# Landmark attention: the negated row maxima as three bfloat16 parts instead of one float32 row

## What was changed

The maxima (f32, L1804 and L1847) are split by VectorE in four dependent small operations into three bfloat16 parts that stand side by side in the 32 columns of a quad. The transposes read and write bfloat16, the copies keep bfloat16, and the accumulating matmuls contract 6 rows (kernel 3) or 12 rows (kernel 1) of bfloat16 with a bfloat16 matrix of ones, where they contracted 2 or 4 rows of f32. In ORDER the step nm3T moves behind the inverse step (1, 9). Constants are cleared, made and loaded to match (left out here, as are the declarations of semaphores).

```diff
-             (("nm3T",), 1), (("inv", 1, 9), 0), (("kc",), 1), (("post",), -1), (("inv", 0, 10), 0),
+             (("inv", 1, 9), 0), (("nm3T",), 1), (("kc",), 1), (("post",), -1), (("inv", 0, 10), 0),
...
-        nm3, nm3T = sb("neg_max3", [128, QUADS, 32]), sb("neg_max3T", [128, 2, 128])
-        nm1, nm1T = sb("neg_max1", [128, tiles, QUADS, 32]), sb("neg_max1T", [128, SEQ])
+        nm3, rest3 = sb("neg_max3", [128, QUADS, 2]), sb("neg_max3_rest", [128, QUADS, 2])
+        nm1, rest1 = sb("neg_max1", [128, tiles, QUADS, 4]), sb("neg_max1_rest", [128, tiles, QUADS, 4])
+        parts3, nm3T = sb("neg_max3_parts", [128, QUADS, 32], BF16), sb("neg_max3T", [128, 2, 128], BF16)
+        parts1, nm1T = sb("neg_max1_parts", [128, tiles, QUADS, 32], BF16), sb("neg_max1T", [128, SEQ], BF16)
+        ones16 = sb("ones16", [128, 128], BF16)
+        split3, split1 = sem("split3_step"), sem("split1_step")
-                            wait(pe, max3_done, n + 1)
-                            ins = pe.transpose(out[:, 0:128], nm3[:, :, :].rearrange("p r x -> p (r x)"), core.ident[:, :])
+                            wait(pe, split3, 4 * n + 4)
+                            ins = pe.transpose(out.bitcast(BF16)[:, 0:128], parts3[:, :, :].rearrange("p r x -> p (r x)"),
+                                               core.ident16[:, :])
-                                    rows = slice(32 * r, 32 * r + 2)
-                                    ins = pe.matmul(Q[:, r, t * SEQ:t * SEQ + SEQ], ones[rows, :], nm3T[rows, :, :],
+                                    rows = slice(32 * r, 32 * r + 6)
+                                    ins = pe.matmul(Q[:, r, t * SEQ:t * SEQ + SEQ], ones16[rows, :], nm3T[rows, :, :],
-                            wait(pe, max1_done, n + 1)
+                            wait(pe, split1, 4 * n + 4)
-                                ins = pe.transpose(out[:, t * 128:t * 128 + 128],
-                                                   nm1[:, t, :, :].rearrange("p r x -> p (r x)"), core.ident[:, :])
+                                ins = pe.transpose(out.bitcast(BF16)[:, t * 128:t * 128 + 128],
+                                                   parts1[:, t, :, :].rearrange("p r x -> p (r x)"), core.ident16[:, :])
-                                    rows = slice(32 * r, 32 * r + 4)
+                                    rows = slice(32 * r, 32 * r + 12)
-                            copy(to, src[:, 0:SEQ]).then_inc(BR.by["act"], 1)
+                            copy(to, (src.bitcast(BF16) if kind == "nm1T" else src)[:, 0:SEQ]).then_inc(BR.by["act"], 1)
+                def split(n, step, whole, rest, part):
+
+                    c = Chain(dve, step, n, 4)
+                    c.link(dve.tensor_copy(part(0), whole))
+                    c.link(dve.tensor_tensor(rest, whole, part(0), ALU.subtract))
+                    c.link(dve.tensor_copy(part(1), rest))
+                    c.last(dve.tensor_tensor(part(2), rest, part(1), ALU.subtract))
+
-                                ins = dve.tensor_reduce(nm3[:, 2 * h:2 * h + 2, 0:2],
+                                ins = dve.tensor_reduce(nm3[:, 2 * h:2 * h + 2, :],
-                            dve.sem_inc(max3_done, 1)
+                            split(n, split3, nm3[:, :, :], rest3[:, :, :], lambda q: parts3[:, :, 2 * q:2 * q + 2])
-                            dve.tensor_tensor(nm3T[:, :, :], matrix(src[:, 0:128], 2), over(W("pair_rows")[:, :], 128), ALU.mult)\
+                            dve.tensor_tensor(nm3T[:, :, :], matrix(src.bitcast(BF16)[:, 0:128], 2), over(W("pair_rows")[:, :], 128), ALU.mult)\
-                                ins = dve.tensor_reduce(nm1[:, t, :, 0:4],
+                                ins = dve.tensor_reduce(nm1[:, t, :, :],
-                            dve.sem_inc(max1_done, 1)
+                            by_quad = lambda a: a[:, :, :, :].rearrange("p t r x -> p (t r) x")
+                            split(n, split1, by_quad(nm1), by_quad(rest1), lambda q: by_quad(parts1)[:, :, 4 * q:4 * q + 4])
-    w["L1a_pair_rows"] = (own[:, None] == np.arange(2)).astype(f)
+    w["L1a_pair_rows"] = ((own[:, None] < 6) & (own[:, None] % 2 == np.arange(2))).astype(f)
-    w["L1a_head_rows"] = (own[:, None, None] == head).astype(f)
+    w["L1a_head_rows"] = ((own[:, None, None] < 12) & (own[:, None, None] % 4 == head)).astype(f)
```

More of the change, by code:

```diff
@@ L1470, in landmark_attention @@
                   {("S2",): ("P2",), ("S3",): ("max3",), ("S1",): ("max1",), ("S3T",): ("exp3", 1), ("S1T",): ("exp1", 1)})
-        of = lambda key, n: B[BR.slot(key, n)]
+        of = lambda key, n: B[BR.slot(key, n)][:, :]
         gx = [G[g][:, 0:4 * WIDE].rearrange("p (q f) -> p q f", q=4) for g in range(2)]
@@ L1479, in landmark_attention @@
         den_done, invd_done, inv3_done, w_done = sem("den_done"), sem("invd_done"), sem("inv3_done"), sem("w_done")
-        max3_done, max1_done, exp3_done, exp1_done = sem("max3_done"), sem("max1_done"), sem("exp3_done"), sem("exp1_done")
+        exp3_done, exp1_done = sem("exp3_done"), sem("exp1_done")
         max3_part, max1_part = sem("max3_part"), sem("max1_part")
+        split3, split1 = sem("split3_step"), sem("split1_step")
         rsum_done, att_done, cleared, filled = sem("rsum_done"), sem("att_done"), sem("cleared"), sem("constants_filled")
@@ L1932, in _ @@
                 norms.rstd_carried(pool, 2)
-                pool.memset(nm3[:, :, :], 0.0)
+                pool.memset(parts3[:, :, :], 0.0)
+                pool.memset(ones16[:, :], 1.0)
                 pool.memset(vx[:, :, HEADS:HEADS + 3, 0:HD], 0.0)
-                pool.memset(nm1[:, :, :, :], 0.0)
+                pool.memset(parts1[:, :, :, :], 0.0)
                 pool.memset(z6x[:, :, :], 0.0).then_inc(cleared, 1)
@@ L2023, in lay_out @@
     return w
-CONVERTED = {"L0f_gate": F32, "L0f_up": F32, "L0f_down": F32, "L1f_select": BF16, "L2f_select": BF16}
+CONVERTED = {"L0f_gate": F32, "L0f_up": F32, "L0f_down": F32, "L1a_head_rows": BF16, "L1f_select": BF16, "L2f_select": BF16}
 class Weights:
```

## What the kernel has to compute

```python
qkv = (x @ w_qkv)                       # q, k, v per head
Q = Q / HD ** 0.5
Q_l = mean of Q over the tokens of each of 64 landmarks;  K_l the same of K
kernel1 = softmax(Q   @ K_l.T)          # 256 x 64 per head
kernel2 = softmax(Q_l @ K_l.T)          # 64 x 64
kernel3 = softmax(Q_l @ K.T)            # 64 x 256
for _ in range(6):                      # V -> inverse of kernel2
    KV = K @ V
    V = 0.25 * V @ (13 * I - KV @ (15 * I - KV @ (7 * I - KV)))
SV = (kernel1 @ V) @ (kernel3 @ v)
out = SV @ w_proj
```

## Where the time went without the edit

| what | value |
|---|---|
| measured, three runs | 2346.35, 2354.05, 2353.12 us; median 2353.12 us |
| profiled execution | 2352.59 us; span in the records 2350.6 us; mean granted clock 0.959 |
| busy share of the span | PE 92%, PE weight load 55%, DVE 59%, ACT 47%, POOL 30% |
| PE clock in the 40 slices | 9 tenths or more in all but three slices |
| DVE second combine of one unit (L1761, 128x256 f32) | 446 ns mean in the stretch from 400 to 1000 us |
| matmul of 128 x 512, f32 (L363) and bf16 (L370), in that stretch | 597 and 383 ns mean; f32 leaves two records for each matmul of the source, bf16 one |
| matmuls that add the maxima (L1575 and L1616) | 374 ns mean of one, x160 and x176 records in that stretch |

### One profiled run, no edit

The page is one execution under the profiler, slowest core; times in us unless marked ns, Lnnn a source line. Parts: engine busy times, 40 slices in busy tenths (PEclk is TensorE's granted clock), DMA queues, the critical chain, the costliest instruction groups (busy, mean ns, idle before and its releaser), DMA issues. The chain is left out here.

```text
span 2350.6 us, 47803 instructions
## 1 busy us (share of the span) xinstructions
PE 2151.4 (92%) x18404; PEld 1291.1 (55%) x18404; DVE 1391.1 (59%) x3738; ACT 1094.6 (47%) x1779; POOL 707.6 (30%) x1411
## 2 busy tenths in 40 slices
PE   6786999999997999997899969999969999899998
PEld 4533777777775444443566644444436666444443
DVE  6964566666665555553788856777648888212111
ACT  3432455455553444442477753333316777433332
POOL 2233233333332001001567630010135775201000
PEclk9997999999998999998799989999978999999999
DMA  2001000000000000001433300000023333000000
GB/s 64 1 8 51 3 3 3 3 3 3 3 3 16 1 0 1 0 0 50 117 103 100 110 27 0 1 1 1 1 83 111 101 103 94 2 5 9 5 9 9
DMA packets 55765, 70.94 MB, mean 30 GB/s; under 512 B 8258, under 2 KB 43394, under 8 KB 55010
## 3 DMA queue, kind: packets, MB, share of 16 engines
q1 hardware_dynamic: 54708, 66.68, 9.7%
q0 software_dynamic: 832, 1.21, 0.2%
HBM read 52.88 MB, written 14.68 MB: 29 GB/s over the span
## 5 line engine op out<-in xcount | busy, mean ns | idle before, releaser
L1294 DVE TENSOR_REDUCE L3a_neg_max<-L3a_R 128x4 f32<-128x1024 f32 x128 | 154.7, 1220 | 32.1 <-PE L3a_R L1098 31.5
L1294 DVE TENSOR_REDUCE L2a_neg_max<-L2a_R 128x4 f32<-128x1024 f32 x128 | 154.7, 1220 | 31.6 <-PE L2a_R L1098 31.0
L379 PE MATMUL L1f_Y<-L1f_hidden,ffn_weights 128*128 128x512 f32 x320 | 162.8, 598 | 1.1 <-ACT L1f_cwT L599 1.1
L503 DVE TENSOR_TENSOR L1f_hidden<-L1f_C,L1f_activated 128x512 f32<-128x512 f32 x128 | 88.5, 692 | 119.4 <-ACT L1f_activated L445 118.5
L445 ACT ACTIVATE L2f_activated<-L2f_G,zero 128x512 f32<-128x512 f32 (+1 forms) x104 | 71.4, 687 | 188.1 <-PE L2f_C L370 172.6
L1185 ACT ACTIVATE L2a_expT<-L2a_R,zero 128x1024 f32<-128x1024 f32 x128 | 140.0, 1112 | 36.2 <-PE L2a_R L1110 36.2
L1185 ACT ACTIVATE L3a_expT<-L3a_R,zero 128x1024 f32<-128x1024 f32 x128 | 140.0, 1112 | 34.7 <-PE L3a_R L1110 34.5
L445 ACT ACTIVATE L1f_activated<-L1f_G,ffn_weights 128x512 f32<-128x512 f32 x128 | 88.0, 687 | 145.4 <-PE L1f_C L370 145.1
L495 DVE SCALAR_TENSOR_TENSOR L3f_hidden<-L3f_U,ffn_weights,L3f_activated 128x512 f32<-128x512 f32 x32 | 23.8, 746 | 214.6 <-ACT L3f_activated L445 214.4
L363 PE MATMUL L1f_G<-L1f_xnT,ffn_weights 128*128 128x512 f32 x280 | 143.1, 596 | 0.0
L1516 PE MATMUL L1a_G<-L1a_3R_R_and_4z_u,L1a_R_and_u 64*64 64x72 f32 x3072 | 123.1, 226 | 19.2 <-DVE L1a_3R_R_and_4z_u L1761 18.8
(11 more groups left out here) (483 smaller groups left out, 4880.9 us busy)
## 6 DMA issues: line engine op xcount, KB each, us to landing
L2a_q_stack<-L2a_scratch SPq DMA_DIRECT2D x32, 288.0 KB
L2a_k_stack<-L2a_scratch SPq DMA_DIRECT2D x96, 96.0 KB
L3a_q_stack<-L3a_scratch SPq DMA_DIRECT2D x32, 288.0 KB
L3a_k_stack<-L3a_scratch SPq DMA_DIRECT2D x96, 96.0 KB
L2a_scratch<-L2a_parts SPq DMA_DIRECT2D x32, 192.0 KB, 3.4
L3a_scratch<-L3a_parts SPq DMA_DIRECT2D x32, 192.0 KB, 3.3
ffn_weights<-in_L1f_w SPq DMA_DIRECT2D x2, 1024.0 KB, 6.7
ffn_weights<-in_L3f_h SPq DMA_DIRECT2D x2, 1024.0 KB, 7.2
```

The costliest lines, as they stand in the source:

```text
L379: ins = pe.matmul(Y[:, :], w, hid[0:items[k].rows, items[k].buffer, :], start=j == 0, stop=j == len(down) - 1 and not more)
L503: ins = dve.tensor_tensor(out, C[b][0:it.rows, :], a, ALU.mult)
L1294: dve.tensor_reduce(nmax[:, n % 2, c // 4, c % 2, at:at + 4], src, AX.X, ALU.max, negate=True)\
```

## Timing with the edit

New time over old: 1.003, so close to no change.

The changed kernel takes 2357.52 us (median of 15 runs, 2355.79 to 2358.41) beside 2349.15 us of the kernel before (15 runs, 2346.35 to 2354.13). The ratio is 1.003 with a 95% interval of 1.0023 to 1.0038: slower by 0.3%, about 7 us (the medians are 8.4 us apart). The profiled execution after took 2357.97 us (span 2356.2 us), the one of before 2352.59 us (span 2350.6 us).

The account below looks back on a forecast made before the run. The prediction took one batch's chain of the inverse through TensorE, ScalarE and VectorE as the bound: 0.85 + 0.9 - 1.2 = about +0.55 us a batch, +9 us for 16. It forecast 2361 us, between 2343 and 2378 us.

Parts of the forecast that it names:

- The half of the sum for kernel 3: Kernel 3's maxima and transposed scores: about +0.9 us a batch from the later copy-out, against 0.3 us off each block.
- the half for kernel 1: Kernel 1's maxima and scores: about +0.85 us a batch for the unhidden split, against 0.3 us off each block.
- bfloat16 blocks: TensorE's four blocks of matmuls with the maxima: 0.3 us off each of 0.43 us, 1.2 us a batch, counting in full.
- The way to the other side: TensorE's time binds in both places, splits cost some 0.35 us each, 1.2 us come off: about 2345 us; faster 0.23.
- Kernel 3's order: nm3T behind inverse step (1, 9): copy-out follows a combine, transposed scores some 0.9 us later; 0.68 us idle hides most of split.
- nothing hides the split: Kernel 1's maxima: TensorE already waits 0.35 us for the combine behind the reduction, so the split adds about 0.85 us a batch.
- the saving of 0.6 us "in full": Kernel 1's blocks, at 0.3 us off each, stand directly ahead of the inverse's next products, so the saving counts in full.

## Looking back

### Why the forecast of slightly slower was right

The forecast was 2361 us, some 8 us more than the 2353.12 us then known, from the sum of +0.85 us of waiting at kernel 1's scores, +0.9 us at kernel 3's and -1.2 us of TensorE time for each of 16 batches: +0.55 us. (Kernel 1 and kernel 3 are the two large score matrices, queries against landmark keys and landmark queries against keys; the combine below is VectorE's step between two products of the inverse.) Measured were 2357.52 us against 2349.15 us, about 7 us by the ratio (1.003, 1.0023 to 1.0038), and +0.57 us for a batch. The side and the size held. The half of the sum for kernel 3 was right by its mechanism; the half for kernel 1 came out by luck, as two errors nearly cancel.

**The main cause.** TensorE became shorter and VectorE's results came later, and the stage runs at the pace of the chain through both. For kernel 3 the new place of the step nm3T puts the copy of the maxima behind a combine of the inverse on VectorE, and TensorE waits 0.75 us for it ahead of the transposed scores. The order alone, in the kernel before, made a batch 1.01 us longer (2363.01 us); the changed kernel gets 0.64 us of that back from the bfloat16 blocks. For kernel 1 the split lies on the path and most of the saving does not: 0.20 us more. 1.01 - 0.64 + 0.20 = 0.57 us. The way to the other side that the forecast named (two splits of 0.35 us each, the blocks' time off in full) did not come about: 0.64 us of the blocks' 1.28 us came off for kernel 3 and 0.10 us for kernel 1, and the order alone cost more than that.

**The bfloat16 blocks: right.** 0.3 us off each block was forecast; a block went from 0.43 to 0.11 us, two of them from 1.94 to 1.30 us for a set of scores (703.48 to 705.42 us before, 710.71 to 712.01 us after).

**Kernel 3's order: right.** The transposed scores were to start 0.9 us later, as the copy of the maxima comes behind a combine; they start 1.02 us later beyond the 0.20 us that the batch had already lost. The split itself was to be hidden in VectorE's 0.68 us of idle time, and is: the combine behind it starts only 0.04 us later on the same count.

**Kernel 1, "nothing hides the split: about +0.85 us": wrong.** The forecast was that VectorE's split delays the next product of the inverse by its whole length. Its rows came from the last batch, which has no queries and keys of a next batch to compute; there that product does start 0.65 us later. In the middle batches TensorE still had the transposes of the maxima to do when VectorE's combine for the first unit was done, and the delay is 0.30 us. And the saving of 0.6 us "in full" behind it: **wrong as well**, 0.10 us of it reached the batch. The two errors, +0.85 for +0.30 and -0.6 for -0.10, nearly cancel. The timeline of a middle batch, first before, then after (the combine, the transposes, the second product, the transposed scores, the normalisation of an older batch with what it waits for, the third product, the next combine in two operations, the fourth product):

```profile
685.03 0.19 DVE L1758 SCALAR_TENSOR_TENSOR L1a_3R_R_and_4z_u<-L1a_R_and_z,L1a_R_and_u 128x32 f32<-128x32 f32 x1
...
685.61 0.44 PE L1606 MATMUL L1a_F<-ident,L1a_neg_max 128*128 128x128 f32 x2
...
685.97 1.22 PE L1516 MATMUL L1a_G<-L1a_3R_R_and_4z_u,L1a_R_and_u 64*64 64x72 f32 x32
...
687.12 0.71 PE L1612 MATMUL L1a_Q<-L1a_qT,L1a_kl_by_head 32*128 32x256 f32 x8
...
688.95 1.20 DVE L217 TENSOR_SCALAR L1a_y_normed<-L1a_y,L1a_post_mean_var,L1a_post_rstd 128x128 f32<-128x128 f32 x2 [2.24 <-POOL L1a_post_rstd L209]
...
689.07 1.22 PE L1516 MATMUL L1a_G<-L1a_R_and_z 64*64 64x72 f32 x32
...
690.27 0.19 DVE L1758 SCALAR_TENSOR_TENSOR L1a_3R_R_and_4z_u<-L1a_R_and_z,L1a_R_and_u 128x32 f32<-128x32 f32 x1
...
690.38 0.48 DVE L1761 SCALAR_TENSOR_TENSOR L1a_3R_R_and_4z_u<-L1a_R_and_z,L1a_R_and_u 128x256 f32<-128x256 f32 x1
...
690.91 1.22 PE L1516 MATMUL L1a_G<-L1a_3R_R_and_4z_u,L1a_R_and_u 64*64 64x72 f32 x32 [0.63 <-DVE L1a_3R_R_and_4z_u L1761]
```

```profile
691.70 0.19 DVE L1771 SCALAR_TENSOR_TENSOR L1a_3R_R_and_4z_u<-L1a_R_and_z,L1a_R_and_u 128x32 f32<-128x32 f32 x1
...
691.93 0.27 PE L1611 MATMUL L1a_F<-ident,L1a_neg_max_parts 128*128 128x128 bf16 x2 [0.24 <-DVE L1a_neg_max_parts L1756]
...
692.28 1.22 PE L1520 MATMUL L1a_G<-L1a_3R_R_and_4z_u,L1a_R_and_u 64*64 64x72 f32 x32
...
693.42 0.71 PE L1617 MATMUL L1a_Q<-L1a_qT,L1a_kl_by_head 32*128 32x256 f32 x8
...
694.73 1.22 PE L1520 MATMUL L1a_G<-L1a_R_and_z 64*64 64x72 f32 x32
...
695.25 1.20 DVE L217 TENSOR_SCALAR L1a_y_normed<-L1a_y,L1a_post_mean_var,L1a_post_rstd 128x128 f32<-128x128 f32 x2 [1.93 <-POOL L1a_post_rstd L209]
...
696.37 0.25 DVE L1771 SCALAR_TENSOR_TENSOR L1a_3R_R_and_4z_u<-L1a_R_and_z,L1a_R_and_u 128x32 f32<-128x32 f32 x1
696.55 0.52 DVE L1774 SCALAR_TENSOR_TENSOR L1a_3R_R_and_4z_u<-L1a_R_and_z,L1a_R_and_u 128x256 f32<-128x256 f32 x1
...
697.12 1.22 PE L1520 MATMUL L1a_G<-L1a_3R_R_and_4z_u,L1a_R_and_u 64*64 64x72 f32 x32 [1.18 <-DVE L1a_3R_R_and_4z_u L1774]
```

The batches open 6.01 us apart (680.17 and 686.18 us). Less that, the combine comes 0.66 us later and the second product, at 692.28, 0.30 us later. The scores are 0.64 us shorter, so the third product, at 694.73, starts 0.35 us earlier. But the combine that the fourth product needs stands behind the normalisation L217 on VectorE. This waits for GpSimd's L209, which follows the result of the second product, and is 0.29 us late like it. The combine behind it starts 0.09 us later than before (696.37 against 690.27), and its two operations take 0.70 us where they took 0.59 us. TensorE waits 1.18 us (0.63 us before), and the fourth product starts 0.20 us late: all but 0.10 of the 0.64 us is gone. With the normalisation put behind the combines the batch was 0.21 us shorter (2353.37 us), and kernel 1's side level with before; with one operation in each split and not four it was 0.44 us shorter (2344.28 us).

**What undoing the order is worth.** With the old order and all else as changed the kernel took 2351.97 us, 0.34 us less for a batch and not the 0.7 us that the wait for the copy of the maxima promised: TensorE then waits for GpSimd's 1.04 us product, which starts 0.43 us later than before. So 0.34 of the 0.57 us goes with the order, 0.20 us is kernel 1's side, and 0.03 us is left.

**The start and the count of batches.** The three runs then known had a median of 2353.12 us, the 15 runs now have 2349.15 us; from there the same sum would give 2358 us. 16 batches were forecast; the loss is paid from the second inverse on, 14 times. 14 x 0.57 is 8 us; the first of these batches still costs less (31.41 us against 31.39 us before), which leaves 7.4 us.

**What stays open.** The version with one cast for a split was 13 us faster than the changed kernel, and faster than the kernel before too (ratio 0.9978, 0.9967 to 0.9988), although its batches are 0.13 us longer than those of before; its shorter batches explain 6 us of the 13 us. In its profile most of the rest lies ahead of the second inverse, where the granted clock rose earlier at the start of the stage, and what made it do so stays open. Such differences are in the whole times of all these runs, so that the agreement of 7.4 us from the batches with about 7 us from the times is in part luck.

### What to carry to other kernels

Before TensorE time is traded for small VectorE operations, look in a middle batch for what ends last behind each shortened matmul: a saving counts only up to the next engine that is late. A split into parts costs little where VectorE was idle ahead of its next step, and much of its length where it was not: four dependent operations were 0.78 us here on 128x32 and 0.69 us on 128x8, and leaving three of them out made a batch 0.44 us shorter, all of it on the side of the larger tile. In a static list the place of one copy can cost more (1.01 us a batch, alone) than the shorter matmuls behind it save (0.64 us).

### What was not expected of the hardware

- VectorE beside GpSimd: the normalisation L217 (two operations, 128x128) took 1.20 us in the batches where GpSimd multiplied beside it (in both kernels), and 0.60 us in the last batch, where it did not; a combine of 0.19 us took 0.49 us when it was moved beside such a product. The Trainium skill, "SBUF — State Buffer", section "Who interferes with whom", says that a VectorE instruction with two inputs in SBUF contends with a GpSimd instruction that reads SBUF, and that the order of issue decides which of the two is blocked; the trace agrees: the combine started 0.17 us behind GpSimd's product and ended 0.04 us after it.
- The clock at the start of the stage: in the profiled executions the second inverse started between 266.14 and 272.09 us, with a granted clock of 0.50, 0.77 or 1.00 in the stretch from 235 to 240 us (0.50 is the 1.2 GHz level, 1.00 the 2.4 GHz level). In the page before, seven of the 40 slices have less than 9 tenths, not three, and one of these is the slice from 176 to 235 us, with 7 tenths. Such a jump at the start is as large as the whole effect of the change, while the length of a batch repeats to 0.01 us.
